# A mixture-of-experts transformer layer on one core: the last group's routing steps reordered, expert 0's third tile split in two

## Chip, cores and metric

One Trainium2 chip, one of its cores. The metric is the device time of one execution in microseconds (us), lower is better; several runs are taken and their median is given.

## What is computed

Images and text make 32 sequences of 69 tokens of 256 numbers. One layer of attention (16 heads of 64) and one of a mixture of experts follow, all in float32.

```
h = concat(layernorm(layernorm(patches) @ W_proj + b) + cls + pos, txt)      # 32 x 69 x 256
q, k, v = layernorm(h) @ q_w, k_w, v_w (+ biases)                             # 16 heads of 64
attn = softmax(q k^T / 8, axis=2)                                             # over the query index
h = h + concat(attn v) @ l_w.T + l_b
xt = layernorm(h).reshape(2208, 256)
logits = xt @ w_g;  top 2 of 8 experts;  probs = softmax over the two
rank of each choice inside its expert; choices past cap = 690 are dropped
h = h + sum over the kept choices of prob * (gelu(xt @ c_fc[e]) @ c_proj[e])
```

## The kernel before

The rows are worked off in 8 groups of 4 sequences (276 rows, 3 tiles of 92). A group has 8 units, one for each pair of heads, numbered m = 0 to 63 over all groups (g, u = divmod(m, 8)). In unit m TensorE turns the values (line 1779), multiplies the context of unit m - 1 (1802), makes the scores of unit m + 1 (1792), and projects q, k and v of unit m + 2 (three blocks of six matmuls, by `three`, lines 1674 to 1676: each product is made of high and low parts, hi*hi + lo*hi + hi*lo). ScalarE copies the projections out with their bias (910), takes exponentials (924) and the high parts; VectorE takes maxima, sums, reciprocals, weighs the values (1222) and makes the low parts (`ctx` 1228, `fc_lo` 1407, `pj_lo` 1412, `xe_lo` 1458 and 1602, `act_lo` 1464 and 1643).

Into the units of group g the routing of group g - 1 is woven. VectorE normalises the rows (`norm_mid_end`, `sent`, 1292); TensorE turns them (`turn_x2`, 1862), ScalarE copies them out (`put_x2T`, 946), TensorE makes the gate's logits (`logit`, 1871), VectorE picks the two best (`pick`). GpSimd works out the weights (`weigh`), for which ScalarE makes one exponential (`put_gap`, 940), stores the rows to memory (`store_x2`) and builds `in_spot` (`spread`, 744). TensorE counts ranks (`count`, 1881) and multiplies `in_row` with `in_spot` into a table of which token sits where (`tabulate`, 1897), which VectorE adds up (`add_table`, 1395). The last group's units hold the routing of group 6 at other places than the groups before (`more` is false there), and more steps: `carry_over`, `find_soon` (indices of the rows that expert 0 already has from groups 0 to 6), `project_last`.

Behind unit 63 the routing of group 7 runs with nothing to lie beside, and expert 0 begins early: its first 384 slots (`HALVES[0]`) are gathered from memory by `fetch_soon`, turned by `turn_first(0)`, expanded by `expand_first` for the 8 blocks f of the hidden layer, and multiplied back by `multiply` for tiles 0, 1 and 2 of 128 slots. The other 306 slots come with group 7's table: `fetch`, `turn_first(1)`, then `stage_d`, which does the rest of expert 0 and after it each of experts 1 to 7. `spare` matmuls on unused data fill gaps of TensorE.

All order is written by hand: each engine has its own program, and the engines wait for each other's semaphores. Four PSUM banks go round among all small products; `unit_uses` lists who uses the next bank, in the order in which TensorE reaches them. In `stage_d` VectorE's activation loop ends an expert's first half, then come the weights of the next expert (`split_fc` on ScalarE, `low_fc` on VectorE) and the next expert's slots (`turn_slots` on TensorE, `put_xe` on ScalarE, `low_xe` on VectorE).

Of the kernel before, what the change touches and what calls it, by code (L numbers as in the profile page):

```python
# [22 lines left out]
ALU = mybir.AluOpType  # L23
# [157 lines left out]
def unit_uses(m):  # L181

    g, u = divmod(m, UNITS)
    blocks = [("qkv", m + LEAD, j) for j in range(3)] if m + LEAD < ALL else []
    uses = []
    more = g + 1 < GROUPS
    turned = [("x2t", g - 1, c) for c in range(KD)]
    if g >= 1 and more and u == 4:
        uses += turned
    if g >= 1 and u == (5 if more else 4):  # L190
        uses += [("logit", g - 1, 0)]
    if m == ALL - 2:
        uses += [("proj", g, c) for c in range(KD)]
    uses += blocks[:2]
    if g >= 1 and u == 2:
        uses += [("ytr", g - 1, n) for n in range(2)]
    uses += blocks[2:]
    if g >= 1 and not more and u == 3:
        uses += turned
    if g >= 1 and u == (7 if more else 5):  # L200
        uses += [("rank", g - 1, 0)]
    if m == ALL - 2:
        uses += [("table", g - 1, 0)]
    if g >= 1 and u in (0, 1):
        uses += [("proj", g - 1, u)]
    if g >= 2 and u == 3:
        uses += [("table", g - 2, 0)]
    if g == 0 and u == 1:
        uses += [("mean", 0, 0)]
    if g + 1 < GROUPS and u == 4:  # L210
        uses += [("xt", g + 1, c) for c in range(KD)]
    return uses


def program(nc, patches, txt, ln1_g, ln1_b, w_proj, b_proj, ln2_g, ln2_b, cls, pos,
# [5 lines left out]
    with ctx:  # L221
# [646 lines left out]
        def _(act):  # L868
# [143 lines left out]
            def unit(m):  # L1012
                g, u = divmod(m, UNITS)
                if m >= 1:
                    put_ctx(Step((m - 1) // UNITS), (m - 1) % UNITS)
                if g >= 1 and u in (1, 2):
                    put_y(Step(g), -1, range(u - 1, u))
                if g + 1 < GROUPS and u == 5:
                    put_xT(Step(g), 1)
                if g >= 1 and u == 4:  # L1020
                    put_x2T(Step(g), -1)
                if m + LEAD < ALL:
                    put_qkv(m + LEAD, 0)
                    put_qkv(m + LEAD, 1)
                if m + 1 < ALL:
                    put_exp(Step(g), u)
                if m + LEAD < ALL:
                    put_qkv(m + LEAD, 2)
                if g >= 1 and u == (6 if g + 1 < GROUPS else 5):
                    put_gap(Step(g), -1)  # L1030
                if m == ALL - 2:
                    for q in range(4):
                        split_fc(Step(0), 0, q)
# [15 lines left out]
            def put_xe(st, shift):  # L1049
                for n in range(2 * KD):  # L1050
# [32 lines left out]
            def stage_d(st):  # L1083
# [14 lines left out]
                if st.i + 1 < NEXP:  # L1098
                    for q in range(4):
                        split_fc(st, 1, q)  # L1100
                    put_xe(st, 1)
# [9 lines left out]
        def _(dve):  # L1111
# [302 lines left out]
            def carry_over():  # L1414
# [11 lines left out]
                dve.wait_ge(s_lane, 3)  # L1426
                dve.tensor_scalar(turn_b[:, :, :], lane[:, :, :], slide[:, 0:1], None, ALU.is_equal).then_inc(s_slide, 1)

            def find_soon():
# [13 lines left out]
                dve.tensor_copy(soon_ix[:, :], soon[:, :]).then_inc(s_soon_ix, 1)  # L1443
                dve.tensor_copy(late_b[:, :, 0:XT], table[:, NEXP, :, :]).then_inc(s_slide, 1)
# [52 lines left out]
            def unit(m):  # L1497
# [14 lines left out]
                if m == ALL - 1:  # L1512
                    low_fc(Step(0), 0, 0)
                    low_fc(Step(0), 0, 1)
# [33 lines left out]
                if u == 7 and not more:  # L1548
                    add_table(st, -1)
                    find_soon()  # L1550
# [5 lines left out]
            low_fc(Step(0), 0, 2)  # L1556
            low_fc(Step(0), 0, 3)
            low_pj(Step(0), 0)
            low_pj(Step(0), 1)
# [4 lines left out]
            pick(last, -1, 1)  # L1564
            share_last()
            low_first(0)
# [39 lines left out]
            for f in range(1, KF):  # L1606
                first_act(f)
                if f in (1, 2):
                    low_pj(Step(0), f + 1)

            def stage_d(st):
# [19 lines left out]
                if first:  # L1631
# [3 lines left out]
                    put_y(2)  # L1635
# [11 lines left out]
                more = st.i + 1 < NEXP  # L1647
                for t in range(XT // 2):
# [4 lines left out]
                if more:  # L1653
                    low_fc(st, 1, 3)
                    low_xe(st, 1, 0)
# [13 lines left out]
        def _(pe):  # L1669
# [259 lines left out]
            def unit(m):  # L1929
# [8 lines left out]
                if u == 4 and before and more:  # L1938
                    turn_x2(st, -1)
                if u == (5 if more else 4) and before:  # L1940
# [12 lines left out]
                if u == 3 and before and not more:  # L1953
                    turn_x2(st, -1)
# [91 lines left out]
            spare(14)  # L2046
            turn_first(0)
            spare(2)
# [10 lines left out]
            pe.wait_ge(s_pj_lo, 4)  # L2059
            for bank in range(BANKS):  # L2060
                pe.wait_ge(s_free[bank], max(nth for at, nth in USE.values() if at == bank))
            for f in range(KF):
                pe.wait_ge(s_half_lo, f + 1)
                for t in range(2):
                    done = multiply(Step(0), t, range(f, f + 1))
                    if f == KF - 1:
                        done.then_inc(s_y, 1)
            multiply(Step(0), 2, range(KF // 2))
            turn_first(1)
            multiply(Step(0), 2, range(KF // 2, KF)).then_inc(s_y, 1)  # L2070

            def stage_d(st):
# [23 lines left out]
                if first:  # L2096
                    wait(pe, s_act_lo, st, lambda i: KF)
# [50 lines left out]
```

## Time and profile before

| | |
|---|---|
| median of 3 runs | 688.4 us (687.09 to 688.86) |
| the profiled execution | 686.76 us |
| its span, first to last instruction | 685.0 us |
| TensorE busy (matmul) | 660.1 us, 96% |
| VectorE busy | 508.8 us, 74% |
| ScalarE busy | 311.8 us, 46% |
| GpSimd busy | 237.2 us, 35% |
| mean granted TensorE clock | 0.995 |

The profile is of one execution; times in it are counted from its first instruction. PE is TensorE, DVE VectorE, ACT ScalarE, POOL GpSimd, SP SyncE. In a timeline a row is one instruction, or several of a kind in a run (x6), with its start, its duration, the line and what it writes and reads; a bracket gives how long the engine stood idle before it and what ended that. Matmuls overlap, so one of 0.29 us may start 0.13 after the one before. Several tiles share memory and go by one name in the rows: `raw` is there for x2T, lane, turn_b and late_b, `held` for the gathered slots, `ctx` for the high and low parts of a context.

### The profile page before, as it was taken

To read this page: it belongs to the slowest core of one execution; us is meant where nothing else is said; L and a number is where in the kernel's file an instruction comes from. 1 tells how busy PE (TensorE), PEld (TensorE's weight loads), DVE (VectorE), ACT (ScalarE), POOL (GpSimd) and SP (SyncE) were. 2 spreads that over 40 slices of the span, in tenths; PEclk is the share of its full clock that TensorE was granted. 3 is DMA by queue.
4 is the path that set the end of the run, shared out by engine and by line. 5 is a ranking of instruction groups with operands and counts; after the bars stand their busy time and mean duration, and the time that the engine had idled before them with its cause. 6 is when DMAs were issued, how large, how long until landed. Compare 5 with 4: busy or idle time off the path is not lost.

```text
span 685.0 us, 16690 instructions
## 1 busy us (share of the span) xinstructions
PE 660.1 (96%) x6493; PEld 625.9 (91%) x6493; DVE 508.8 (74%) x1170; ACT 311.8 (46%) x686; POOL 237.2 (35%) x299
## 2 busy tenths in 40 slices
PE   8989999999999999999999889899999999999994
PEld 6878899899998999999999879899999999999994
DVE  6978877888988889888886886775758484757561
ACT  4454544545445454454554455443434352625330
POOL 5664010220401303102023155553545445354513
PEclk9999999999999999999999999999999999999997
DMA  7931000000000000000000233634444334342202
GB/s 266 275 95 30 1 2 18 4 17 18 20 17 2 19 19 20 17 2 20 17 19 19 66 101 109 160 87 133 102 86 115 79 103 95 100 93 93 31 9 23
DMA packets 33530, 42.81 MB, mean 62 GB/s; under 512 B 7522, under 2 KB 27124, under 8 KB 33467
## 3 DMA queue, kind: packets, MB, share of 16 engines
q1 hardware_dynamic: 20171, 27.85, 13.0%
q0 software_dynamic: 11120, 11.44, 9.5%
q10 hardware_dynamic: 2176, 2.64, 1.3%
q8 instruction: 44, 0.72, 0.5%
q14 instruction: 19, 0.16, 0.1%
HBM read 32.76 MB, written 10.25 MB: 63 GB/s over the span
## 4 chain that ended last, share of the span: by engine, by line
PE 74%; DVE 16%; issue 3%; SPq 2%; ACT 2%; POOL 1%; POOLq 0%; DVEq 0%; DMA 0%; ACTq 0%
PE pair L1674 12%; PE pair L1675 11%; PE pair L1676 11%; PE lone L1674 8%; PE lone L1675 7%; PE lone L1676 7%; PE ct_ps L1802 4%; PE pair L1792 4%; PE vt_ps L1779 3%; PE lone L2010 2%; DVE vals L1222 2%; DVE top L1203 2%; DVE zsum L1212 2%; SPq L484 2%; DVE expo L1206 2%
## 5 line engine op out<-in xcount | busy, mean ns | idle before, releaser
L860 POOL DMA_INDIRECT out<-yrow,held x48 | 76.0, 1583 | 101.2 <-DVE yrow L1629 92.6
L1089 ACT ACTIVATE act_f<-pair 128x384 f32<-128x384 f32 (+1 forms) x120 | 48.7, 455 | 74.6 <-PE pair L1676 74.6
L1674 PE MATMUL pair<-xe_hi,fc_hi 128*128 128x384 f32 (+1 forms) x256 | 82.1, 321 | 0.5 <-DVE xe_lo L1458 0.5
L1676 PE MATMUL pair<-xe_hi,fc_lo 128*128 128x384 f32 (+1 forms) x256 | 82.5, 322 | 0.0
L1675 PE MATMUL pair<-xe_lo,fc_hi 128*128 128x384 f32 (+1 forms) x256 | 82.3, 321 | 0.0
L924 ACT ACTIVATE expo<-expo 69x552 f32<-69x552 f32 x64 | 42.5, 664 | 57.4 <-DVE expo L1206 56.7
L910 ACT ACTIVATE qkv<-pair,bq_sb 128x276 f32<-128x276 f32 x97 | 47.2, 486 | 35.1 <-PE pair L1676 34.7
L910 ACT ACTIVATE qkv<-lone,bq_sb 128x276 f32<-128x276 f32 x95 | 46.1, 485 | 34.4 <-PE lone L1676 34.2
L1674 PE MATMUL pair<-xT_hi,wq_hi 128*128 128x276 f32 x194 | 60.0, 309 | 0.0
L1674 PE MATMUL lone<-xT_hi,wq_hi 128*128 128x276 f32 x190 | 58.5, 308 | 0.4 <-DVE z_row L1149 0.4
L841 POOL DMA_INDIRECT held<-token_rows,found_ix x45 | 49.8, 1107 | 21.2 <-issue 12.4
L1675 PE MATMUL pair<-xT_lo,wq_hi 128*128 128x276 f32 x194 | 56.3, 290 | 0.0
L1676 PE MATMUL pair<-xT_hi,wq_lo 128*128 128x276 f32 x194 | 56.1, 289 | 0.0
L1675 PE MATMUL lone<-xT_lo,wq_hi 128*128 128x276 f32 x190 | 55.2, 291 | 0.0
L1676 PE MATMUL lone<-xT_hi,wq_lo 128*128 128x276 f32 x190 | 55.0, 290 | 0.0
L1643 DVE TENSOR_TENSOR act_lo<-act_f,act_hi 128x690 fp32r<-128x690 f32 (+1 forms) x64 | 53.0, 828 | 2.2
L1674 PE MATMUL lone<-pj_hi,act_hi 128*128 128x256 f32 x192 | 54.1, 282 | 0.0
L1675 PE MATMUL lone<-pj_lo,act_hi 128*128 128x256 f32 x192 | 53.9, 281 | 0.0
L1676 PE MATMUL lone<-pj_hi,act_lo 128*128 128x256 f32 x192 | 53.9, 281 | 0.0
L1212 DVE TENSOR_REDUCE zsum<-expo 69x8 f32<-69x552 f32 x64 | 46.0, 718 | 6.5 <-ACT expo L924 5.3
L1641 DVE CAST act_hi<-act_f 128x690 fp32r<-128x690 f32 (+1 forms) x64 | 33.9, 529 | 22.0 <-ACT act_f L1089 19.6
L928 ACT ACTIVATE ctx<-ct_ps 128x276 fp32r<-128x276 f32 x64 | 25.1, 392 | 53.8 <-PE ct_ps L1802 53.8
(290 smaller groups left out, 2002.4 us busy)
## 6 DMA issues: line engine op xcount, KB each, us to landing
raw_fc<-c_fc SPq DMA_DIRECT2D x8, 1024.0 KB, 5.6
raw_pj<-c_proj SPq DMA_DIRECT2D x8, 1024.0 KB, 6.1
raw<-w_qkv SPq DMA_DIRECT2D x6, 512.0 KB, 9.7
out<-h SPq DMA_DIRECT2D x8, 276.0 KB
token_rows<-sent POOLq DMA_DIRECT2D x7, 285.7 KB, 7.3
raw<-patches SPq DMA_DIRECT2D x3, 384.0 KB, 4.8
raw<-patches ACTq DMA_DIRECT2D x3, 384.0 KB, 6.9
raw<-w_l ACTq DMA_DIRECT2D x1, 1024.0 KB, 7.2
```

The source lines that it names most:

```text
L841: pool.indirect_dma_start(xg[p][0:n, t, :], None, x2_dram, bass.IndirectOffsetOnAxis(ap=found_ix[p][0:n, t:t + 1].bitcast(U32), axis=0), b ...
L860: pool.indirect_dma_start(out, bass.IndirectOffsetOnAxis(ap=xg[p][0:n, t, D:D + 1].bitcast(U32), axis=0), yrow[p][0:n, t, :], None, bounds ...
L910: act.activation(qkv[m % RING][:, j, :], shared[bank][:, 0:GT], ACT.Identity, bias=bq_sb[:, c:c + 1]).then_inc(s_free[bank], 1)
L924: act.activation(e, e, ACT.Exp, scale=SCALE).then_inc(s_exp, 1)
L1089: gelu = act.activation(act_f[f % 2][:, a:b], pair[f % 2][:, h, 0:b - a], ACT.Gelu)
L1212: dve.tensor_reduce(zsum[:, :], expo[u % 2][:, :, :], AX, ALU.add).then_inc(s_zs, 1)
L1641: dve.tensor_copy(act_hi[:, f, w], act_f[f % 2][:, w]).then_inc(s_act_hi, 1)
L1643: dve.tensor_tensor(act_lo[:, f, w], act_f[f % 2][:, w], f32(act_hi[:, f, w]), ALU.subtract)\
L1674: pe.matmul(dst, l_hi, r_hi, start=(first and n == 0), stop=False)
L1675: pe.matmul(dst, l_hi, r_lo, start=False, stop=False)
L1676: done = pe.matmul(dst, l_lo, r_hi, start=False, stop=(last and n == len(terms) - 1))
L1792: done = pe.matmul(pair[0][0:SEQ, e, s], qkv[m % RING][r, 1, s], qkv[m % RING][r, 0, s], start=True, stop=True)
```

## The change

No arithmetic changes and no work is added or taken away; instructions change places on four engines, and with them the order in which the PSUM banks go round.

```
TensorE, unit()
-                if u == 4 and before and more:
+                if u == 4 and before:
                     turn_x2(st, -1)
-                if u == (5 if more else 4) and before:
+                if u == 5 and before and more:
                     logit(st, -1, "x2t", x2T, wg_sb)
...
                     project_qkv(m + LEAD, 2)
-                if u == 3 and before and not more:
-                    turn_x2(st, -1)
+                if u == 4 and before and not more:
+                    logit(st, -1, "x2t", x2T, wg_sb)

TensorE, behind the units
-            spare(14)
+            spare(10)
             turn_first(0)
-            spare(2)
+            spare(6)
             count(last, -1)
...
-            pe.wait_ge(s_pj_lo, 4)
...
                 pe.wait_ge(s_half_lo, f + 1)
+                pe.wait_ge(s_pj_lo, f // 2 + 1)
...
+            turn_first(1)
             multiply(Step(0), 2, range(KF // 2))
-            turn_first(1)
-            multiply(Step(0), 2, range(KF // 2, KF)).then_inc(s_y, 1)

TensorE, stage_d(), behind the expansions
                 if first:
+                    multiply(st, 2, range(KF // 2, KF)).then_inc(s_y, 1)
                     wait(pe, s_act_lo, st, lambda i: KF)

ScalarE, unit()
                     put_ctx(Step((m - 1) // UNITS), (m - 1) % UNITS)
+                if g == GROUPS - 1 and u == 5:
+                    put_gap(Step(g), -1)
...
-                if g >= 1 and u == (6 if g + 1 < GROUPS else 5):
+                if g >= 1 and g + 1 < GROUPS and u == 6:
                     put_gap(Step(g), -1)

ScalarE, stage_d()
                 if st.i + 1 < NEXP:
+                    if first:
+                        put_xe(st, 1, range(2))
                     for q in range(4):
                         split_fc(st, 1, q)
-                    put_xe(st, 1)
+                    put_xe(st, 1, range(2 if first else 0, 2 * KD))

VectorE, carry_over() and find_soon() give their last line each to
+            def ready_slide():
+                dve.wait_ge(s_lane, 3)
+                dve.wait_ge(s_carried, 4)
+                dve.tensor_scalar(turn_b[:, :, :], lane[:, :, :], slide[:, 0:1], None, ALU.is_equal).then_inc(s_slide, 1)
                 dve.tensor_copy(late_b[:, :, 0:XT], table[:, NEXP, :, :]).then_inc(s_slide, 1)

VectorE, unit() and behind it
                 sum_exp(st, u)
                 if m == ALL - 1:
-                    low_fc(Step(0), 0, 0)
-                    low_fc(Step(0), 0, 1)
+                    add_table(st, -1)
+                    find_soon()
...
                 if u == 7 and not more:
-                    add_table(st, -1)
-                    find_soon()
+                    ready_slide()
...
-            low_fc(Step(0), 0, 2)
-            low_fc(Step(0), 0, 3)
-            low_pj(Step(0), 0)
-            low_pj(Step(0), 1)
+            for q in range(4):
+                low_fc(Step(0), 0, q)
...
             pick(last, -1, 1)
+            low_first(0)
             share_last()
-            low_first(0)
...
                 first_act(f)
-                if f in (1, 2):
-                    low_pj(Step(0), f + 1)
+                if f <= 4:
+                    low_pj(Step(0), f - 1)

VectorE, stage_d()
                     low_first(1)
-                    put_y(2)
...
+                if first:
+                    put_y(2)
+                    low_xe(st, 1, 0)
                 for t in range(XT // 2):
                     if more:
                         low_fc(st, 1, t)
...
-                if more:
+                if more and not first:
                     low_xe(st, 1, 0)
```

`unit_uses` is changed in the same way as TensorE's units.

TensorE in the last group, from the end of unit 3 (projections of unit 61) into unit 4, before. `ident,sent` is the row turn, `in_spot,in_row` the table, `vt_ps` the value turn, `ct_ps` the context, `pair<-qkv` the scores, `wg_sb,raw` the gate; the names in brackets are the semaphores that the instruction waits for:

```order
L1862 MATMUL pair<-ident,sent 128x92 [waits s_free0,s_x2]
...
L1862 MATMUL pair<-ident,sent 128x92 [waits s_free1]
...
L1897 MATMUL lone<-in_spot,in_row 128x96 [waits s_free2,s_spread,s_in_row]
...
L1779 MATMUL vt_ps<-ident,qkv 69x128 [waits s_val,s_free0]
...
L1802 MATMUL ct_ps<-expo,vals 64x69 [waits s_c_lo,s_val,s_exp]
...
L1792 MATMUL pair<-qkv 69x69 [waits s_sub,s_free2,s_free1]
...
L1871 MATMUL lone<-wg_sb,raw 92x8 [waits s_free3,s_free1,s_free0]
...
L1674 MATMUL pair<-xT_hi,wq_hi 128x276 [waits s_free0]
```

and with the change (lines count 8 more here):

```order
L1905 MATMUL pair<-in_spot,in_row 128x96 [waits s_free0,s_spread,s_in_row]
...
L1787 MATMUL vt_ps<-ident,qkv 69x128 [waits s_val,s_free0]
...
L1810 MATMUL ct_ps<-expo,vals 64x69 [waits s_c_lo,s_val,s_exp]
...
L1800 MATMUL pair<-qkv 69x69 [waits s_sub,s_free2,s_free1]
...
L1870 MATMUL pair<-ident,sent 128x92 [waits s_free1,s_x2]
...
L1870 MATMUL lone<-ident,sent 128x92 [waits s_free2]
...
L1682 MATMUL lone<-xT_hi,wq_hi 128x276 [waits s_free3]
...
L1682 MATMUL pair<-xT_hi,wq_hi 128x276 [waits s_free1]
...
L1879 MATMUL lone<-wg_sb,raw 92x8 [waits s_free2,s_free1]
```

The table matmuls, the value turn, the context and the scores now stand ahead of the row turn, and the three projections of unit 62 between the row turn and the gate.

VectorE in unit 63, the last, before (`ctx_1<-ct_ps` is the context's low part, `raw<-raw,slide` turn_b, `raw<-table` late_b):

```order
L1427 TENSOR_SCALAR raw<-raw,slide 128x640 [waits s_lane]
L1212 TENSOR_REDUCE zsum<-expo 69x8 [waits s_exp]
L1214 RECIPROCAL zinv<-zsum 69x8 [waits s_zs]
L1407 TENSOR_TENSOR fc_lo<-raw_fc,fc_hi 128x2x256 [waits s_fc_hi] x2
L1228 TENSOR_TENSOR ctx_1<-ct_ps,ctx_0 128x276 [waits s_c_hi]
L1222 TENSOR_TENSOR vals<-vt_ps,zinv 69x512 [waits s_ctx,s_vt,s_zi]
L1395 TENSOR_TENSOR table<-table,pair 128x192 [waits s_full1]
...
L1443 CAST soon_ix<-soon 128x3 [waits s_soon]
L1444 CAST raw<-table 128x2x6
L1228 TENSOR_TENSOR ctx_1<-ct_ps,ctx_0 128x276 [waits s_c_hi]
```

and with the change:

```order
L1216 TENSOR_REDUCE zsum<-expo 69x8 [waits s_exp]
L1218 RECIPROCAL zinv<-zsum 69x8 [waits s_zs]
L1399 TENSOR_TENSOR table<-table,pair 128x192 [waits s_full1]
...
L1445 CAST soon_ix<-soon 128x3 [waits s_soon]
L1232 TENSOR_TENSOR ctx_1<-ct_ps,ctx_0 128x276 [waits s_c_hi]
L1226 TENSOR_TENSOR vals<-vt_ps,zinv 69x512 [waits s_ctx,s_vt,s_zi]
L1451 TENSOR_SCALAR raw<-raw,slide 128x640 [waits s_carried,s_lane]
L1452 CAST raw<-table 128x2x6
L1232 TENSOR_TENSOR ctx_1<-ct_ps,ctx_0 128x276 [waits s_c_hi]
L1411 TENSOR_TENSOR fc_lo<-raw_fc,fc_hi 128x2x256 [waits s_fc_hi] x4
```

The table sum and the indices changed places with the weight pieces, and turn_b stands behind the values.

TensorE behind expert 0's late expansions, before:

```order
L1676 MATMUL pair<-xe_hi,fc_lo 128x306
L1979 MATMUL vt_ps<-ident,held 128x128 [waits s_xg1_0,s_xe_lo,s_act_lo,s_pj_lo]
L1979 MATMUL vt_ps<-ident,held 128x128 x2
L1979 MATMUL ct_ps<-ident,held 128x128 [waits s_xe_lo,s_xg1_1]
L1979 MATMUL ct_ps<-ident,held 128x128 x2
L1674 MATMUL pair<-pj_hi,act_hi 128x256
```

and with the change:

```order
L1684 MATMUL pair<-xe_hi,fc_lo 128x306
L1682 MATMUL pair<-pj_hi,act_hi 128x256 [waits s_pj_lo]
L1683 MATMUL pair<-pj_lo,act_hi 128x256
L1684 MATMUL pair<-pj_hi,act_lo 128x256
...
L1987 MATMUL vt_ps<-ident,held 128x128 [waits s_xe_lo,s_xg1_0,s_act_lo]
L1987 MATMUL vt_ps<-ident,held 128x128 x2
L1987 MATMUL ct_ps<-ident,held 128x128 [waits s_xe_lo,s_xg1_1]
```

Twelve matmuls, the third tile's last four blocks, now stand between the expansions and expert 1's transposes.

## Rows read from the trace of the kernel before

**Rows 1.** Busy time by stretch: length, busy us by engine, PEclk, DMA, GB/s.

```profile
520.00:600.00 80.00, 80.00 (x596) 80.00 (x595) 53.51 (x90) 35.23 (x80) 39.48 (x32) 1.00 0.42 103
...
676.00:678.00 2.00, 0.00 (x0) 0.00 (x0) 0.18 (x1) 0.00 (x0) 1.48 (x2) 0.89 0.24 26
```

**Rows 2.** Timeline of PE, last group to expert 1: start, us, line, operation, [wait <-releaser].

```profile
378.41 0.70 PE L1862 MATMUL pair<-ident,sent 92*128 92x92 f32 x6 [1.79 <-DVE sent L1292]
...
378.94 0.42 PE L1897 MATMUL lone<-in_spot,in_row 92*128 92x96 bf16 x6
...
381.58 1.12 PE L1871 MATMUL lone<-wg_sb,raw 128*92 128x8 f32 x12 [0.48 <-ACT raw L946]
...
382.56 0.37 PE L1674 MATMUL pair<-xT_hi,wq_hi 128*128 128x276 f32 x1
...
384.94 0.60 PE L1779 MATMUL vt_ps<-ident,qkv 128*69 128x128 f32 x4
...
396.79 0.42 PE L1897 MATMUL pair<-in_spot,in_row 92*128 92x96 bf16 x6 [1.55 <-issue]
...
400.71 0.71 PE L1802 MATMUL ct_ps<-expo,vals 69*64 69x69 f32 x16
...
411.25 0.42 PE L1674 MATMUL pair<-xe_hi,fc_hi 128*128 128x384 f32 x1 [0.50 <-DVE xe_lo L1458]
...
415.56 0.43 PE L1897 MATMUL lone<-in_spot,in_row 92*128 92x96 bf16 x6
...
427.80 0.37 PE L1674 MATMUL pair<-pj_hi,act_hi 128*128 128x256 f32 x1
...
429.31 0.31 PE L1674 MATMUL pair<-xe_hi,fc_hi 128*128 128x306 f32 x1
...
437.71 0.52 PE L1979 MATMUL vt_ps<-ident,held 128*128 128x128 f32 x3 [1.49 <-issue]
...
442.29 0.52 PE L1979 MATMUL vt_ps<-ident,held 128*128 128x128 f32 x3 [0.88 <-DVE xe_lo L1602]
```

**Rows 3.** Timeline of DVE, the same stretch.

```profile
379.40 0.35 DVE L1395 TENSOR_TENSOR table<-table,lone 128x192 f32<-128x192 f32 x1 [1.04 <-PE lone L1897]
...
380.93 0.45 DVE L1228 TENSOR_TENSOR ctx<-ct_ps,ctx 128x276 fp32r<-128x276 f32 x1 [0.31 <-ACT ctx L928]
...
383.30 0.17 DVE L1301 COPY logits<-lone 92x24 f32<-92x24 f32 x1
...
389.66 0.20 DVE L1348 TENSOR_TENSOR rank<-lone,carry 92x48 f32<-92x48 f32 x1 [0.35 <-PE lone L1884]
...
395.77 1.26 DVE L1427 TENSOR_SCALAR raw<-raw,slide 128x640 bf16<-128x640 f32 x1
...
397.83 1.24 DVE L1407 TENSOR_TENSOR fc_lo<-raw_fc,fc_hi 128x512 fp32r<-128x512 f32 x2
...
399.34 0.68 DVE L1222 TENSOR_TENSOR vals<-vt_ps,zinv 69x512 f32<-69x512 f32 x1
...
401.12 0.17 DVE L1444 CAST raw<-table 128x12 bf16<-128x12 f32 x1
...
409.82 0.17 DVE L1258 TENSOR_SCALAR denom<-e_gap 92x3 f32<-92x3 f32 x1 [0.44 <-POOL e_gap L771]
...
413.73 1.51 DVE L1464 TENSOR_TENSOR act_lo<-act_e,act_hi 128x384 fp32r<-128x384 f32 x1 [0.27 <-ACT act_hi L1071]
...
417.34 0.55 DVE L1464 TENSOR_TENSOR act_lo<-act_e,act_hi 128x384 fp32r<-128x384 f32 x1
...
437.14 0.48 DVE L1643 TENSOR_TENSOR act_lo<-act_f,act_hi 128x306 fp32r<-128x306 f32 x1
```

**Rows 4.** Timeline of POOL, the same stretch.

```profile
390.56 0.19 POOL L703 TENSOR_TENSOR denom<-e_gap,minus 92x3 f32<-92x3 f32 x1 [4.37 <-ACT e_gap L940]
...
413.65 1.18 POOL L744 TENSOR_TENSOR in_spot<-chosen,tile_id 92x576 bf16<-92x576 f32 x1
```

**Rows 5.** Timeline of SP, behind the late half's gather.

```profile
423.92 0.40 SPq L544 DMA_DIRECT2D raw_fc<-c_fc  x1
```

More of the change, by code:

```diff
@@ L187, in unit_uses @@
     turned = [("x2t", g - 1, c) for c in range(KD)]
-    if g >= 1 and more and u == 4:
+    if g >= 1 and u == 4:
         uses += turned
-    if g >= 1 and u == (5 if more else 4):
+    if g >= 1 and more and u == 5:
         uses += [("logit", g - 1, 0)]
@@ L197, in unit_uses @@
     uses += blocks[2:]
-    if g >= 1 and not more and u == 3:
-        uses += turned
+    if g >= 1 and not more and u == 4:
+        uses += [("logit", g - 1, 0)]
     if g >= 1 and u == (7 if more else 5):
@@ L1047, in scale_last, with put_xe @@
                 return act.activation(sent[:, t, 0:D], h2[:, t, :], ACT.Identity, bias=fall[:, t:t + 1], scale=m_rs[:, t:t + 1])
-            def put_xe(st, shift):
-                for n in range(2 * KD):
+            def put_xe(st, shift, pieces=range(2 * KD)):
+                for n in pieces:
                     c, h = n // 2, n % 2
@@ L1425, in carry_over @@
                     .then_inc(s_carried, 1)
-                dve.wait_ge(s_lane, 3)
-                dve.tensor_scalar(turn_b[:, :, :], lane[:, :, :], slide[:, 0:1], None, ALU.is_equal).then_inc(s_slide, 1)
             def find_soon():
```

## The prediction

> **What bounds the kernel now.** The first view is busy time by stretch: from 520 to 600 us TensorE is busy 80.00 of 80 us [rows 1], so the experts' part behind the change is a queue of matmuls, and whatever arrives earlier there ends earlier. The second is TensorE's timeline around the change, where each bracket is a wait. In the last group there are three: 1.79 us ahead of the row turn (the x2 transposes), 0.48 ahead of the gate matmuls, 1.55 ahead of the table matmuls; at expert 0 three more: 0.50 ahead of the first expansion, 1.49 ahead of expert 1's transposes, 0.88 ahead of their second half [rows 2]. Together 6.69 us. The third is the timeline of VectorE, which feeds nearly all of these waits and in that stretch has few gaps itself [rows 3]; GpSimd's and SyncE's timelines say where two of the chains start [rows 4, 5].
>
> **Part 1, row turn behind the scores.** The transposes wait for VectorE's normalised rows. Behind them stand the table matmuls of the group before, a value turn, a context and the scores of unit 61: from 378.94 to 381.10 (381.58 less its 0.48), 2.16 us [rows 2], all fed already. Put ahead, they fill 376.62 to 378.78, past the 378.41 at which the rows were there. Gain 1.79. The gate matmuls then stand behind all three projections of unit 62 (382.56 to 384.94, 2.38 us [rows 2]), time enough for ScalarE's two copies: gain 0.48.
>
> **Part 2, gate exponential ahead of the projections.** The table matmuls wait for in_spot on GpSimd. Its chain sat 4.37 us at the denominator until ScalarE had made e_gap [rows 4], which stood behind three projection copies and an exponential. Moved up, e_gap comes within some tenths of the gap it reads, and the chain ends about 4 us earlier. Behind it on ScalarE wait the first projection copies of unit 63 (an estimated 0.5 us; the scores that read them come later): nothing. Gain 1.55. TensorE alone would thus reach the last context, at 400.71 [rows 2], 3.82 us earlier, at 396.9.
>
> **What is late next: VectorE.** The last context needs the last weighted values, written from 399.34 and done 0.68 later, at 400.02 [rows 3]. I follow that chain.
> - Three waits go with their causes: 1.04 ahead of the table sum, 0.31 ahead of a context copy, 0.35 ahead of the rank sum [rows 3]: 1.70.
> - The turn_b comparison of 1.26 us [rows 3] now stands behind the values: about 1.2 less.
> - Two fc_lo pieces (1.24 together) leave, table sum and early indices come in: from 400.02 to the next operation at 401.12 [rows 3] they take 1.1. Less 0.1.
> - New: the logits. The gate matmuls now end at 378.78, plus 0.53 of transposes (378.41 to 378.94), plus 2.38, plus 0.98 (381.58 to 382.56): 382.67, as late as before. VectorE took the logits at 383.30 and now stands ready 1.35 sooner, at 381.95 [rows 3]: it waits 0.7.
> - New: with the values so early, the context copy ahead of them waits for ScalarE, which first makes four fc_hi pieces; estimate 0.3, between nothing and the 0.62 by which a value chain and its reader stood apart (400.02 to 400.71, rounded).
>
> So the values end at 400.02 - 3.0 + 1.0 = 398.0; with releases between the engines (0.05 to 0.1 us each in the rows, up to 0.4 in all) context starts at 398.3. Gain 2.4 of the 3.82; TensorE waits 1.4 us there instead. Bounds: twice the new waits leave 1.5, none of them gives 3.8. I take 2.4, as each was worked out from rows.
>
> **From there to expert 0.** The same amounts of work follow on VectorE (four splits, fc_lo or pj_lo), on TensorE (16 spare matmuls, 10 and 6 now instead of 14 and 2). The early indices, made at about 401.1 so far, are ready four microseconds sooner, so the early gather moves more than its reader does. All shifts by 2.4. **Denominator behind the halves:** it waited 0.44 ahead of xe_lo and ran 0.3 [rows 3], so xe_lo moves up 0.74 more. TensorE had waited 0.50 for it [rows 2] and then stands at its spare matmuls, which hang on the count: gain 0.5; bounds nothing and 0.74. The weights of the denominator reach GpSimd 0.4 later on their way to memory, hidden behind the indices of the late half. The two pj_lo pieces moved behind the activations cost nothing as long as each is there before its projection step; VectorE's act_lo pieces run ahead of TensorE from 417.34 on [rows 3], by some 3 us at the last.
>
> **Part 3, the split third tile.** Its second half, 427.80 to 429.31, is 1.51 us of matmuls [rows 2]. It moves behind the eight late expansions, where TensorE waited 1.49 for the last act_lo (437.14 plus 0.48 [rows 3]). It covers that: gain 1.4, bounds 0.9 (ScalarE's and VectorE's chain 0.5 later) and 1.49. The late half's transposes come sooner by the same 1.4 plus the half tile; the late rows had landed by 423.92, where SyncE's load that waits for them went out [rows 5], and are wanted at 427.2 - 2.9 - 1.4 = 422.9, themselves 2.9 earlier, at 421.0. No wait.
>
> **Part 4, expert 1's first half ahead of fc_lo.** The 0.88 went to xe_lo standing behind four fc_lo pieces. Now ScalarE copies and VectorE splits the first half before the weights: ready 2 to 2.5 us after the transposes, while TensorE has 24 matmuls (2.9 us at 0.12) in between. Gain 0.85; bounds nothing and 0.88. The weights follow: halves and weights take some 5 us from the transposes, TensorE's 64 matmuls until it reads them 7.7. The third tile's scaling waits behind the activations, and its scatter has a whole expert for it.
>
> **Sum.** 2.4 + 0.5 + 1.4 + 0.85 = 5.15, say 5.1 us. The profiled execution took 686.76, so 681.6; it stands 1.6 below the median of the runs, 688.4, and I give the time against that: **683.3**. Bounds: 1.5 + 0 + 0.9 + 0 = 2.4 (686.0) and 3.8 + 0.74 + 1.49 + 0.88 = 6.9 (681.5).
>
> **One row against it.** The first act_lo took 1.51 us where the next took 0.55 [rows 3]. It started 0.08 after GpSimd's in_spot, which ran 413.65 to 414.83 [rows 4], and ended 0.4 after it: it stood still until in_spot was through. Both starts move by nearly the same, so which comes first is open. If act_lo does, in_spot ends some 0.5 later, at 412.4 instead of 411.9; TensorE comes to the table matmuls at 415.56 - 2.9 = 412.7 [rows 2]. The cost is nothing to 0.3, inside the range. The Trainium skill, "SBUF — State Buffer", section "Who interferes with whom", says that a VectorE instruction with two SBUF inputs and a GpSimd one that reads SBUF exclude each other for the whole instruction, and that issue order decides who blocks. By that rule the sum would be between 4.8 and 5.1, by the row as it lies 5.1.
>
> **Rivals.**
> - *VectorE gives back the whole group.* For it: it has hardly a gap in the stretch and takes over as the bound in my own sum. Against: 3.0 us of its chain leave, and the new waits would have to be 3, not 1. It leaves 2.75: 685.6.
> - *The late half is the next wait.* If the late gather hangs on the last rows' store and not on the indices, it lands at 423.9 as before, and TensorE stands 1.0 at the transposes: gain 4.1, 684.3. For it: the gather waits for that store too. Against: the store is issued far ahead, at expert 0's start.
> - *VectorE is not the bound.* Both of its new waits vanish and TensorE keeps 3.82: about 6.6, 681.8.
> - *The clock falls: slower.* TensorE gets a new wait of 1.4 before the last context and about 0.7 at the count, in a stretch of spare matmuls and transposes. If the first let the granted clock fall to its lower level, 1.2 GHz, from 398 until the expansions are under way near 410, 12 us of matmuls would take 24: 12 lost, 5 gained, 695. It decides at an idle time like the one behind the last matmul, where the clock's mean over 676 to 678 is 0.89 with no matmul in it [rows 1]. Against: the 1.79 wait [rows 2] is longer than any that I foresee, and the matmuls behind it ran at full pace.
> - *Nothing to see.* The waits only change place and the kernel ends where it did: 688.4.
>
> **How the numbers follow.** Forecast 0.65, the group given back 0.10, late half 0.10, VectorE free 0.08, clock 0.03, nothing 0.04. A measurement of this kernel can tell about 0.3%, 2.1 us, from no change. Forecast, late half and VectorE free are faster by more, 0.83, and of the first rival 0.08 is: 0.91. Nothing and the rest of that rival: 0.06. Slower: 0.03. The range reaches from VectorE free, less the runs' own scatter, to the group given back: 681.5 to 685.8. The clock, nothing and the far edge of the first rival stay outside.
>
> **What would show it.** Right: no wait ahead of the row turn and the table matmuls; a new one of 1 to 2 us ahead of the last context, named after VectorE's vals; VectorE waiting 0.5 to 1 for the logits; the first expansion at 408.3 or so instead of 411.25; no wait above 0.2 between the late expansions and expert 1's transposes, none at their second half; 80 of 80 busy behind. Wrong: the last context at 397 (VectorE not the bound) or at 400 (given back), a DMA as what the late transposes wait for, or a granted clock below 1 between 398 and 412.

## The result and the profile after

The changed kernel takes **682.0 us** (median of 16 runs, 680.99 to 686.83). Before, timed beside it, took 688.5 (16 runs, 687.0 to 693.33). The medians differ by 6.4 us; the ratio is 0.9897, 95% interval 0.9881 to 0.9913: about 7 us less (6 to 8). The forecast was 683.3 with a range down to 681.5; 0.9897 of 688.4 is 681.3, just below it.

The two profiled executions differ by less: 686.76 and 682.68, 4.1 us. Where the other two to three come from is the question of the experiments. First the steps, as the trace shows them. Line numbers are higher here by 8 on TensorE, by 4 or more on VectorE and by up to 4 on ScalarE.

TensorE's timeline of the changed kernel, where [rows 2] stand for before:

```profile
368.19 0.71 PE L1810 MATMUL ct_ps<-expo,vals 69*64 69x69 f32 x16
...
378.87 0.46 PE L1870 MATMUL pair<-ident,sent 92*128 92x92 f32 x3
...
381.73 1.07 PE L1879 MATMUL lone<-wg_sb,raw 128*92 128x8 f32 x12
...
393.46 0.43 PE L1905 MATMUL pair<-in_spot,in_row 92*128 92x96 bf16 x6
...
398.74 0.71 PE L1810 MATMUL ct_ps<-expo,vals 69*64 69x69 f32 x16 [1.28 <-DVE vals L1226]
...
407.13 0.55 PE L1998 MATMUL vt_ps<-ident,held 128*128 128x128 f32 x3 [1.61 <-DMA held<-token_rows,soon_ix]
...
409.68 0.33 PE L1682 MATMUL pair<-xe_hi,fc_hi 128*128 128x384 f32 x1
...
424.13 0.49 PE L1998 MATMUL vt_ps<-ident,held 128*128 128x128 f32 x3
...
434.73 0.55 PE L1987 MATMUL vt_ps<-ident,held 128*128 128x128 f32 x3 [0.20 <-DVE act_lo L1647]
...
438.29 0.49 PE L1987 MATMUL vt_ps<-ident,held 128*128 128x128 f32 x3
...
443.66 0.34 PE L1682 MATMUL pair<-xe_hi,fc_hi 128*128 128x384 f32 x1
```

No bracket stands at the row turn, the gate, the table or the first expansion (409.68) any more, and the waits of 1.49 and 0.88 around expert 1's transposes have shrunk to 0.20 and nothing. Two of over 0.3 are new: 1.28 at the last context, for VectorE's values, which was foreseen, and 1.61 at the first rows of expert 0 (407.13), for a DMA, which was not; before, the same rows cost 0.21.

VectorE's timeline of the changed kernel, against [rows 3]:

```profile
382.90 0.18 DVE L1305 COPY logits<-lone 92x24 f32<-92x24 f32 x1 [0.81 <-PE lone L1879]
...
397.60 0.45 DVE L1232 TENSOR_TENSOR ctx<-ct_ps,ctx 128x276 fp32r<-128x276 f32 x1 [0.27 <-ACT ctx L928]
397.96 0.68 DVE L1226 TENSOR_TENSOR vals<-vt_ps,zinv 69x512 f32<-69x512 f32 x1
398.56 0.54 DVE L1451 TENSOR_SCALAR raw<-raw,slide 128x640 bf16<-128x640 f32 x1
...
408.25 0.56 DVE L1466 TENSOR_TENSOR xe_lo<-vt_ps,xe_hi 128x384 fp32r<-128x384 f32 x1 [0.75 <-ACT xe_hi L1064]
...
412.08 0.56 DVE L1472 TENSOR_TENSOR act_lo<-act_e,act_hi 128x384 fp32r<-128x384 f32 x1 [0.18 <-ACT act_hi L1073]
412.56 1.18 DVE L1577 TENSOR_TENSOR second<-place_of,carry 128x48 f32<-128x48 f32 x1
```

GpSimd's timeline of the changed kernel, against [rows 4]:

```profile
386.11 0.19 POOL L703 TENSOR_TENSOR denom<-e_gap,minus 92x3 f32<-92x3 f32 x1 [0.31 <-ACT e_gap L940]
...
388.70 1.33 POOL L721 DMA_DIRECT2D token_rows<-sent  x1 [0.39 <-POOL sent L713]
...
401.04 1.57 POOL L801 DMA_INDIRECT held<-token_rows,soon_ix  x1 [8.15 <-DMA token_rows<-sent]
...
412.08 1.59 POOL L744 TENSOR_TENSOR in_spot<-chosen,tile_id 92x576 bf16<-92x576 f32 x1
...
417.20 1.12 POOL L841 DMA_INDIRECT held<-token_rows,found_ix  x1 [3.52 <-DMA token_rows<-sent]
```

The denominator's wait fell from 4.37 to 0.31, as part 2 meant. But the early gather (`soon_ix`), whose indices were ready at 397.3, went out at 401.04: GpSimd stood idle 8.15 ahead of it, and what ended that was the store of group 6's rows. In the timeline of before the store and the gather stand here:

```profile
393.30 1.33 POOL L721 DMA_DIRECT2D token_rows<-sent  x1 [0.39 <-POOL sent L713]
...
402.18 1.18 POOL L801 DMA_INDIRECT held<-token_rows,soon_ix  x1 [5.49 <-DVE soon_ix L1443]
```

The store took 7.3 us then, to 400.6, and the gather waited for its indices; now the store went out 4.6 sooner and landed only 0.6 sooner, and the gather went out 1.1 sooner. The chain of waits of the changed kernel has the store and the last of the three early gathers (start, us, what):

```profile
388.70 11.35 DMA token_rows<-sent
...
404.25 2.84 DMA held<-token_rows,soon_ix
```

### The profile page after: what moved, and what is told of

Its sections match the earlier page's. It is cut to its first block, busy times and chain, and to the rows that moved or that the text cites. A ratio compares the mean times of both kernels' runs of the same rounds, so it can differ in the third digit from the quotient of the medians.

```text
span 680.9 us, 16697 instructions
## 1 busy us (share of the span) xinstructions
PE 659.3 (97%) x6493; PEld 625.9 (92%) x6493; DVE 508.2 (75%) x1170; ACT 311.1 (46%) x686; POOL 238.3 (35%) x299
## 4 chain that ended last, share of the span: by engine, by line
PE 72%; DVE 14%; DMA 4%; issue 3%; SPq 2%; ACT 1%; POOL 1%; POOLq 0%; DVEq 0%
PE pair L1682 12%; PE pair L1683 11%; PE pair L1684 11%; PE lone L1682 7%; PE lone L1683 7%; PE lone L1684 7%; PE pair L1800 4%; PE ct_ps L1810 4%; PE vt_ps L1787 3%; PE lone L2018 2%; DVE vals L1226 2%; DVE zsum L1216 2%; DVE top L1207 2%; DMA token_rows<-sent 2%; SPq L484 2%
## 5 line engine op out<-in xcount | busy, mean ns | idle before, releaser
L1682 PEld LDWEIGHTS pair<-xe_hi,fc_hi 128*128 128x128 f32 x256 | 48.5, 189 | 0.0
```

The lines of the kernel that those rows point to most:

```text
L1682: pe.matmul(dst, l_hi, r_hi, start=(first and n == 0), stop=False)
```

## The experiments

The kernels ran in three groups (experiments 1, 2, 3, 8; 4, 5, 6, 9; 7, 10, 11), each beside its own runs of before, whose medians were 690.1, 690.6 and 688.6. Ratios are to those.

**1. Before once more.** No edit.

> The unchanged kernel once more. The change took 6.4 us between the medians of 16 runs each, but only 4.1 us between the two profiled executions (686.76 and 682.68); the profiled execution of before was faster than each of its 16 timed runs. Theory: that execution was a lucky one, and another one has a later first expansion (411.25 there), because the early gather or the store ahead of it landed later: time 688.4, and a trace that is 1 to 2 us longer in one stage between 390 and 450. Rival A: the scatter lies in the start, ahead of the first context at 57.9, and then it is no part of the change. Rival B: this execution repeats the first, 686.8, and the traces do not tell where 2.3 us of the gain are from.

689.9 against 690.1; profiled 688.91. Both traces of before show the same waits of 1.79 and 1.55 and the same durations up to 399. Then TensorE itself is slower. Busy time by stretch of this second trace (length; busy us and number of instructions of TensorE's matmuls, its weight loads, VectorE, ScalarE and GpSimd; then the granted clock, DMA share, GB/s):

```profile
396.00:398.00 2.00, 0.63 (x10) 0.66 (x10) 1.97 (x5) 2.00 (x5) 1.19 (x2) 1.00 0.84 255
398.00:400.00 2.00, 2.00 (x26) 1.76 (x24) 1.97 (x6) 1.00 (x3) 0.00 (x0) 0.84 0.25 83
400.00:402.00 2.00, 2.00 (x10) 2.00 (x10) 1.72 (x8) 0.00 (x0) 0.00 (x0) 0.50 0.09 27
402.00:404.00 2.00, 2.00 (x24) 1.67 (x24) 0.00 (x0) 0.42 (x2) 1.17 (x1) 0.81 0.00 0
```

and of the first:

```profile
398.00:400.00 2.00, 2.00 (x24) 1.93 (x21) 2.00 (x5) 0.42 (x2) 0.00 (x0) 1.00 0.27 87
400.00:402.00 2.00, 2.00 (x28) 1.77 (x27) 1.25 (x9) 0.53 (x2) 0.00 (x0) 1.00 0.00 0
```

Behind the wait for the table, the granted clock fell to 0.50, that is 1.2 instead of 2.4 GHz; it was back at 1.00 from 404 on, with TensorE busy throughout. The last context stands 5.45 us behind the table matmuls (397.37 to 402.82), 3.92 in the first trace [rows 2]: 1.5 us. The other 0.6 of the 2.15 between the two executions lies ahead of this stretch: the row turn already starts at 379.00 instead of 378.41, and the first context at 58.62 instead of 57.86, as rival A has it. The runs' mean clocks tell how usual this is: of the 30 runs of this kernel in the group the five shortest (687.3 to 688.3) had 0.993 to 0.995, the five longest (692.8 to 693.7) 0.984 to 0.987. So the theory's time and stage came, and its cause, a late gather, did not: most of the scatter goes with the clock.

**2. The change without its expert part.**

The late half's transposes stand between the third tile's two halves again, expert 1's first half behind the weights.

```
+            multiply(Step(0), 2, range(KF // 2))
             turn_first(1)
-            multiply(Step(0), 2, range(KF // 2))
+            multiply(Step(0), 2, range(KF // 2, KF)).then_inc(s_y, 1)
...
-                    if first:
-                        put_xe(st, 1, range(2))
...
-                if first:
-                    put_y(2)
-                    low_xe(st, 1, 0)
...
```

> The changed kernel with its two changes at expert 0 undone: the third tile in one piece again, expert 1's first half behind the weights again. What is left is the last group and the denominator. By the two traces this part is worth 1.6 us up to the first expansion, and the expert part 2.5: then this kernel takes 688.4 - 1.6, or 686.8 (ratio to before 0.9975). Theory that the uncounted 2.3 us lie ahead of the first expansion (the early gather, issued sooner): 684.5, ratio 0.994. Rival: they lie at the late half, as the late rows land later in most runs than in the one profiled: 686.8 and more.

685.2 (5 runs; ratio 0.9915, 0.9883 to 0.9947), 4.9 below its before. That is far more than the 1.6 of the traces and near the theory's 684.5, though not for the cause that it names: the gather is no earlier here. Its own trace has a lower clock behind the gather's wait (1.63 us; 0.78, 0.50, 0.87 over 406 to 412).

**3. The expert part alone.**

> The kernel before with the two changes at expert 0 alone: the third tile split around the late half, expert 1's first half ahead of the weights. The forecast gave these 1.4 + 0.85 = 2.25 us: 686.2, ratio 0.9967, with no wait over 0.2 ahead of expert 1's transposes. Rival (the uncounted 2.3 us lie here): 683.9, ratio 0.9935. Rival (without the earlier group the late half's rows are the next wait): 687.4, ratio 0.9985, with a DMA named ahead of the late transposes.

688.3 (0.9967, 0.994 to 0.9993), the ratio that the sum gave. In its trace the first expansions of expert 0 and 1 are 33.97 us apart (411.88, 445.85), 36.49 before (411.25 [rows 2] and this row of the same timeline): 2.5 us, with no wait over 0.2 around expert 1's transposes. Its runs spread as before's do, 684.5 to 690.2.

```profile
447.74 0.34 PE L1674 MATMUL pair<-xe_hi,fc_hi 128*128 128x384 f32 x1
```

**4. Before, its waits filled with work.**

```
+                if st.i == GROUPS - 1:
+                    bank = free(st, "x2t", shift, 0)
+                    for _ in range(12):
+                        pe.matmul(shared[bank][:, 0:D], wl_hi[:, 0, 0:128], wl_hi[:, 0, :], start=True, stop=True)
                 wait(pe, s_x2, st, lambda i: i + shift + 1)
```

The same stands ten times ahead of the table's wait, and nine times, on `act_hi`, ahead of expert 1's transposes.

> The kernel before, in which 12, 10 and 9 spare matmuls on unused data fill most of TensorE's three waits of 1.79 (row turn), 1.55 (table) and 1.49 us (expert 1's transposes); nothing else changes and nothing starts sooner. Theory: what the sum missed is the clock behind these waits. In the second trace of before the granted clock was 0.84, 0.50 and 0.81 over 398 to 404, behind the 1.55 wait, and the last context came 1.7 us late; in the first trace it was 1.00 throughout. With the waits filled the clock stays up: the median falls by 1.5 to 3.5 us below that of before, to about 687 or its fastest runs, and the spread shrinks. Rival: the lower clock has nothing to do with the waits: same median as before within 0.5 us, same spread. Rival: the spare matmuls delay what is behind them: slower by up to 1 us.

**687.4 against 690.6** (0.996, 0.994 to 0.9981). Nothing starts sooner: the row turn stands at 379.03, 379.00 in experiment 1. Seven of ten runs lie between 686.97 and 687.47 at clocks of 0.993 to 0.997. So in this series the waits cost about 3 us in clock alone, beside their own length, as the theory had it. The other three runs stand 1 to 2 us higher at 0.993; the one trace shows where: 0.88, 0.50 and 0.77 over 382 to 388, behind what is left of the row turn's wait (0.36) and the gate's 0.48.

**5. Part 1 undone in the changed kernel.** The row turn goes back behind unit 61's projections, the gate behind unit 62's scores, the bank order with them.

> The changed kernel with part 1 undone: the row turn stands behind unit 61's projections again and the gate behind unit 62's scores. Its waits of 1.79 and 0.48 come back. By the instructions alone little is lost: the gate's logits come at the same time, TensorE's 1.28 ahead of the last context goes, the context is about 1.0 later, and the early gather's rows, which wait for the store, still set the first expansion: 682 to 683 where the clock stays up. Theory (the clock behind a long wait): a median of 683 to 684.5, with a lower clock in some runs. Rival (the sum's own terms): the full 1.79 + 0.48 less 1.4 come through to the end, +0.9 on every run.

686.5 (684.0 to 692.6; 0.9942, 0.9914 to 0.997): 4 us above the 682.0 and 682.4 of the changed kernel in the other series. Busy time by stretch in its trace:

```profile
378.00:380.00 2.00, 0.24 (x2) 0.02 (x1) 1.95 (x5) 0.96 (x3) 0.00 (x0) 1.00 0.09 30
380.00:382.00 2.00, 1.96 (x24) 1.65 (x26) 0.98 (x2) 0.09 (x1) 0.00 (x0) 0.78 0.00 0
382.00:384.00 2.00, 2.00 (x31) 1.70 (x28) 0.99 (x4) 0.98 (x3) 0.00 (x0) 0.50 0.00 0
...
390.00:392.00 2.00, 2.00 (x27) 1.61 (x27) 0.84 (x2) 0.59 (x2) 0.00 (x0) 0.66 0.00 0
```

One wait of 1.79 (to 380.04) is followed by ten microseconds at or near the lower clock, 0.50 in every stretch from 382 to 390. Both theories were too low: even the shortest run, at 0.995, stands 2 above the changed kernel's median, where 0 to 0.9 was expected. Of those 2 us the trace, disturbed as it is, shows a wait of 2.42 for the late rows at 433.79, which the changed kernel doesn't have; whether the undisturbed runs have it too is open.

**6. Part 2 undone.** `put_gap` back behind the projection copies.

> The changed kernel with part 2 undone: the gate exponential stands behind unit 63's projection copies again. GpSimd's denominator then waits some 3.4 us more, so in_spot ends about 396.3 instead of 392.9, TensorE stands some 3 us ahead of the table matmuls, and VectorE, where the table sum now stands ahead of the last values, is held too; group 6's rows are stored 3.4 us later. Expected: last context near 401.6 (398.74 in the changed kernel), the first expansion 2 to 3 us later, 685 to 686, and up to 1.7 more where the clock falls behind that wait. Rival: the 1.28 ahead of the last context takes up most of it: 683.5.

686.4 (0.9941, 0.9917 to 0.9966), as expected. The table waits 3.29 us, the clock over 398 to 406 is 0.67, 0.50, 0.50, 0.63, and the last context comes at 405.73, 4 us later than expected; in this trace the clock cost 3.4 us there (length of each stretch times what is missing from 1.00) and 1.7 more at 84 to 90. Part 2 is what lets the table sum stand ahead of the last values on VectorE; without it that order holds everything up.

**7. Denominator first again.**

```
+            share_last()
             low_first(0)
-            share_last()
```

> The changed kernel with the denominator ahead of the halves again. The sum gave 0.5 us to this edit. In the changed kernel's trace the halves wait for ScalarE until 408.25, and GpSimd's value for the denominator is there at 408.23, so in this order the low parts come 0.35 later, at 409.6, still ahead of the last spare matmul, which ends at 409.7. Theory: the edit is worth nothing beside the late gather: 682.0, first expansion at 409.7. Rival (the sum): 0.5 slower, 682.5, the first expansion at 410.2 and VectorE's wait of 0.44 back.

683.4 (682.2 to 685.9), the changed kernel beside it 682.4 (681.4 to 686.2): above both theories, and the intervals (0.989 to 0.9943, beside it 0.9876 to 0.9932) do not separate the two kernels. The trace supports the rival by its order: denom waits 0.77 for GpSimd and xe_lo follows 0.30 later. But its clock fell behind the gather's wait of 1.63 (409 to 413), so the first expansion's time can't be read.

**8. The second weights behind the store.**

```
 load_fc(slice(0, 1))
+sp.wait_ge(s_sent, 16 * (GROUPS - 1))
 load_pj(slice(0, 1))
```

> The changed kernel, in which SyncE sends the load of expert 0's second weights only when group 6's rows are stored. In the changed kernel's trace the early gather went out at 401.04, behind that store (11.35 us from its issue at 388.70), and TensorE stood 1.61 us for its rows at 407.13. Theory: the store is slow since 4 MB of weights, asked for at 387.1 and 387.6, are on the same DMA engines; with half of that load held back the rows land 2 to 4 us sooner, the wait of 1.61 goes, and the time falls by 1.0 to 1.6, to 680.4 to 681.0 (the second weights land by 412, and their low parts are wanted from 413 on). Rival A: the store takes its 11 us by itself: the gather goes out at 401, the second weights land after 413, and the time is 682 or up to 3 us more. Rival B: the wait goes, but VectorE's weight pieces come late and give it back: 682.

682.7 (681.9 to 685.8, 4 runs): the time of rival B, and its course, with ScalarE where it names VectorE. The two loads are 1 MB each, 2 MB and not the 4 MB of the expectation. The chain of waits of this kernel shows both halves of it:

```profile
388.88 7.11 DMA token_rows<-sent
396.01 5.60 DMA raw_pj<-c_proj
...
401.63 1.15 ACT pj_hi L1011 x2
```

With one megabyte held back the store took 7.11 us instead of 11.35, the gather went out at 398.51, and the 1.61 wait is gone. What took its place is ScalarE, in whose order the weights' split stands ahead of the last rows' copies: it waited 1.56 for the weights, TensorE 0.95 for the copies. The Trainium skill, "DMA: Bandwidth & Descriptors", section "Queues, rings and completion order", says that each DMA engine goes round the queues it has work for, packet by packet; the store sharing its engines with the loads, and shorter with one load less, agrees with it.

**9. The same, with ScalarE's order mended.**

```
+            put_y(Step(GROUPS), -1)
             split_pj(Step(0), 0)
             split_pj(Step(0), 1)
-            put_y(Step(GROUPS), -1)
+            take_rows()
             split_pj(Step(0), 2)
             split_pj(Step(0), 3)
-            take_rows()
```

> The changed kernel in which the load of expert 0's second weights waits for the store of group 6's rows, as in the run before, and ScalarE splits those weights behind the copies of the last rows (two pieces there, two behind the copies that follow). In the run before the rows were stored in 7.1 us instead of 11.4 and the 1.61 wait went, but ScalarE stood 1.56 for the weights ahead of the rows' copies, TensorE 0.95 ahead of turning them. Theory: without that stand the first expansion comes at about 408.7 instead of 409.7, and the time falls by 0.8 to 1.2, to 680.8 to 681.2. Rival: VectorE's chain from the last rows to the counts is late whatever the gather does (0.59 ahead of the count in the run before): 682.

681.8 (681.68 to 682.05, 4 runs). TensorE's timeline:

```profile
405.67 0.55 PE L1999 MATMUL vt_ps<-ident,held 128*128 128x128 f32 x3
...
407.58 0.21 PE L1890 MATMUL lone<-chosen_b,tri 92*92 92x16 bf16 x1 [0.32 <-DVE chosen_b L1345]
...
408.73 0.34 PE L1683 MATMUL pair<-xe_hi,fc_hi 128*128 128x384 f32 x1
```

The gathered rows come without a wait and the first expansion 1.0 us sooner than in the changed kernel, where the theory had it. The profiled executions differ by as much, 681.73 and 682.68; the medians do not, 681.8 and 682.0, which is the rival's time. What holds it now is VectorE's choice of experts (0.32 ahead of the count).

**10 and 11. The changed kernel and the last one, side by side.**

> The changed kernel once more, beside before and the next kernel on one chip. Theory (waits that lower the clock are gone): 682.0 within 0.5, nearly all runs at a mean clock of 0.994 to 0.996, while before's runs spread from 687 to 693 with clocks down to 0.984; ratio 0.988 to 0.990. Rival: the changed kernel meets the lower clock as often as before and its first series was lucky: a median of 684 or more.

> The kernel with the second weights held back until group 6's rows are stored, split behind the last rows' copies, once more, timed beside the changed kernel. In its first trace the first expansion came 1.0 us sooner than in the changed kernel's. Theory: 0.8 to 1.1 us below the changed kernel, 681.0 to 681.3. Rival: held back weights cost elsewhere what they give: the same within 0.3.

682.4 (681.43 to 686.15) and 681.8 (681.65 to 682.08), six runs each; ratios 0.9904 (0.9876 to 0.9932) and 0.9895 (0.9869 to 0.9921). The median falls by 0.6, which the intervals don't separate: less than the 0.8 to 1.1 expected of the last kernel, more than its rival's 0.3. The changed kernel's median came as expected, its clocks did not: three of its six runs lie below 0.994. What differs plainly is the spread. The changed kernel's profiled run took 686.15, and its trace has the clock down twice. One fall is like that of before's second trace, here behind the gather's wait (1.51):

```profile
406.00:408.00 2.00, 1.65 (x15) 1.45 (x14) 1.66 (x11) 0.87 (x2) 1.67 (x4) 1.00 0.27 76
408.00:410.00 2.00, 0.84 (x4) 0.84 (x5) 1.39 (x8) 0.60 (x1) 1.70 (x6) 0.71 0.25 68
410.00:412.00 2.00, 2.00 (x13) 1.98 (x12) 1.26 (x4) 1.75 (x4) 0.82 (x3) 0.50 0.00 0
```

The other stands 300 us ahead of the change, behind a wait of 1.15 that ends at 82.99:

```profile
84.00:86.00 2.00, 1.86 (x28) 1.62 (x23) 2.00 (x3) 1.33 (x3) 0.00 (x0) 0.65 0.04 8
86.00:88.00 2.00, 2.00 (x11) 2.00 (x10) 1.93 (x6) 0.49 (x1) 0.00 (x0) 0.50 0.00 0
```

Each took 1.7 us. The early one stands in the traces of experiments 5, 6 and 7 too, behind the same wait (1.00 to 1.19 there), and the trace of experiment 3 has one at 40 to 46. No edit here touches these places. So part of the scatter, and 1.7 us of each of these profiled times, has nothing to do with the waits that the change takes away.

All ten runs of the last kernel, 9 and 11 together, lie within 0.5 us, and neither of its traces has the clock below 1.00 while TensorE is at work. That the gather's wait is gone from it is shown; that none of its runs met an early fall is not explained by its edits and may be luck. It is the steadiest of the kernels here, and none has a lower median.

## Why the prediction fell short

Two rows of before's timelines of TensorE and VectorE are counted from below:

```profile
367.89 0.71 PE L1802 MATMUL ct_ps<-expo,vals 69*64 69x69 f32 x16
...
415.17 0.20 DVE L1572 TENSOR_TENSOR second<-place_of,carry 128x48 f32<-128x48 f32 x1
```

- **The last group: right in mechanism and size.** From the sixth context before it, at 367.89 before and 368.19 now, to the last one it was 32.82 us and is 30.55: 2.27 sooner for the 2.4 forecast. Every wait came where it was put: the logits 0.81 (0.7), the context copy 0.27 (0.3), the last context 1.28 (1.4). VectorE took back what the sum said. The bounds of this term do not come out of its own chain, though: twice the new waits leave 1.4 and none of them 3.4 (400.71 less 399.3 or 397.3), not 1.5 and 3.8, and the value chain and its reader stood 0.69 apart, not 0.62. The forecast does not use them.
- **To expert 0: wrong.** "so the early gather moves more than its reader does" fails: the gather hangs on the store as well, and that landed at 400.0, not four but 0.6 us sooner, beside two megabytes of weights whose loads had gone out 1.1 and 1.6 us ahead of it (387.56 and 387.10 on SyncE's queue; before 3.5 and 4.0 us ahead, 389.81 and 389.35). The rival on the late half thought of a store too, but of another one, the last rows', and for the late gather. That gather does wait for it now (3.52 at 417.20) and still goes out 1.0 us sooner than before, and TensorE has no wait for its rows at 424.13. At the early rows TensorE stands 1.61 us; the first expansion is 1.87 sooner, counted from the same context as above, not 2.9. What the denominator's 0.5 is worth beside that, experiment 7 did not settle.
- **The split tile and expert 1's halves: right.** 2.25 forecast; 36.49 us between the first expansions became 33.98, 2.5, and the same in the kernel with these two edits alone.
- **The row against it.** The activation and in_spot start together at 412.08 now. The activation took 0.56 and in_spot 1.59, where in_spot took 1.18 before [rows 4]; and the comparison behind the activation (412.56) took 1.18, ending 0.07 after in_spot, where before it took 0.20 (415.17). All 13 traces here show one or the other. Where in_spot starts first (7 of them) it takes 1.17 or 1.18 and the activation is drawn out to between 0.96 and 1.52; where the activation starts first or level (6), it takes 0.56, in_spot 1.44 to 1.59 and the comparison 1.18 or 1.19. So which of them gives way has turned round, and the table had nothing to wait for, inside the 0 to 0.3 allowed. The Trainium skill's rule ("SBUF — State Buffer", "Who interferes with whom") agrees: one of the two stands still, and which comes first decides.
- **By the instructions, then, 4.4 for 5.1.** 1.87 + 2.51, and the two profiled executions bear it out (4.1, with a start 0.3 to 0.7 later). That alone would have made 684.0 of 688.4, inside the range.
- **The step that failed: the sum's base.** It was made against one execution, 686.76, in which the clock never fell while TensorE was at work, and taken off a median, 688.4, as if what lies between them would stay. "it stands 1.6 below the median of the runs" was noted and left unexplained. Experiment 1's trace shows what another execution has there: 1.5 us lost at 1.2 GHz behind the wait for the table. Experiment 4 shows that this goes when the waits go: filling them alone, with no instruction earlier, took 3.2 us off the median of its series, down to 687.4, near that first execution. The change takes away three such waits (1.79, 1.55, 1.49) and puts in one of 1.61, and most of what the clock cost goes with them: 14 of the changed kernel's 16 runs have a mean clock of 0.994 or more, 7 of the 30 of before in experiment 1's series.
- **How far that adds up.** The medians differ by 6.4 and the traces by 4.1. Of the 2.3 between, 1.7 is before's median above its profiled execution (688.46, 686.76). Experiments 1 and 4 put this down to the clock; how much of it are early falls like that of experiment 10, which the change leaves alone, the timed runs do not show. The other 0.65 is the changed kernel's median below its own profiled execution (682.03, 682.68); that one shows no fall either, and no run here says why. Whether the gain is 6.4 or the ratio's 7 the interval leaves open. That the forecast came within 1.3 us of the median is in part luck: the gather gave 1.0 less than the sum took for it and the base hid up to 1.7, and the two misses work against each other.
- **The clock rival had the right mechanism on the wrong side.** It priced a fall as a loss of the changed kernel, and was set aside as "the 1.79 wait [rows 2] is longer than any that I foresee, and the matmuls behind it ran at full pace". They did in that execution; in experiment 5 behind the same wait of 1.79 they didn't. One trace can't tell what happens in some runs only.

What decides whether a fall follows a wait stays open. In the 13 traces here, of 16 waits of 1.48 to 3.29 us between 370 and 440, 6 were followed by one, of 8 waits of 1.25 to 1.37 none, and one fall stood behind the pair of 0.36 and 0.48. But of the 13 waits of 0.92 to 1.19 us at 82 us, one in each trace, 4 were followed by one too, so the length of a single wait does not decide it.

## What to carry to other kernels

Where a profiled execution is shorter than every timed run, the median holds something that the trace doesn't show: take a second trace and look at the granted clock behind each long wait of TensorE before subtracting a gain from the median. A wait of TensorE can cost more than its length: taking it away can pay twice, and filling it with spare matmuls, where nothing useful fits, can save the part that the clock costs. And where a step is moved up, look at every semaphore its DMA waits for, and at which loads share the DMA engines with the transfer behind that semaphore.

## What had not been expected of the hardware

- The granted clock fell to 0.50 in the middle of a kernel whose TensorE is 96% busy, behind single waits of 1.00 to 3.29 us, in some executions and not in others with the same waits. Summed over the rows (their length times what is missing from 1.00), a fall took 1.7 us in most cases, 3.4 behind the table's wait in experiment 6 and 5.1 behind the row turn's in experiment 5.
- A store of 286 KB took 11.35 us beside 2 MB of loads and 7.11 beside one of them; the last of the gathers that waited for it landed in 2.84.
